# Five-layer graph network on one Trainium2 core: layer 0 sums twelve instead of eleven of its 25 chunks of nodes as dense strips

## The chip, the core and the metric

The kernel runs on one core of one Trainium2 chip. The metric is the device time of one launch in microseconds (us). A core has five engines that each work through a queue of their own in order: TensorE (PE in the profile, PEld is its loading of weights), VectorE (DVE), ScalarE (ACT), GpSimd (POOL) and SyncE (SP), which here only issues transfers. They signal each other by semaphores.

## What is computed

12,500 nodes with 128 features, 200,000 edges sorted by destination. The part of the reference that matters:

```
h = jnp.maximum(_layernorm(x), 0.0)
h = jnp.maximum(h @ enc_w1.T + enc_b1, 0.0) @ enc_w2.T + enc_b2
def step(h, w):                       # five times, w = conv_w[layer]
    m = h @ w
    agg = jax.ops.segment_sum(m[src], dst, num_segments=n_nodes)
    gi = agg @ gru_wih.T + gru_bih
    gh = h @ gru_whh.T + gru_bhh
    ...                               # r, z, n: the gates of a GRU
    return ((1.0 - z) * n + z * h, None)
h, _ = jax.lax.scan(step, h, conv_w)
h = jnp.maximum(h, 0.0)
out = jnp.maximum(h @ dec_w1.T + dec_b1, 0.0) @ dec_w2.T + dec_b2
return x + jax.nn.sigmoid(out)
```

Where the time goes is `segment_sum(m[src], dst)`: for each node the sum of the rows of its neighbours. The product with `conv_w` is folded into the weights of the GRU, so that the sum runs over rows of `h` itself (the "table", each row as a high and a low half of 128 numbers).

## The kernel before

**Two ways to sum.** The nodes are cut into 25 chunks of 512 (`CHUNK`; the last, chunk 24, has 256). A chunk's sums are made in one of two ways.

- *Gathered*: 8 groups of 64 nodes to a chunk, 8 tiles of 128 edges to a group. POOL gathers the source rows of each tile with an indirect DMA (`gather_half`, L1007; four buffers of one group, called slots), DVE makes the 0/1 matrices that say which edge goes to which node (`select`, L1501), PE multiplies them (`sum_group`, 8 matmuls, L1957), DVE adds the two halves (`combine`, L1532), PE transposes the result (`place_group`, L1964), and DVE adds it into the running sums (`add`, L1550).
- *Dense*: the chunk's sums are a product of the whole table (98 blocks of 128 rows, two halves, kept in `parts`) with the chunk's columns of the matrix of edge counts. This product is called a strip. The counts lie in memory as bytes (`adjacency`). A strip has 14 pieces of 7 blocks; SP loads each piece (`load_piece`, L755, into `raw`), ACT widens it to fp32 (`expand_unit`, L1201, into `counts`) and PE multiplies it (`sum_unit`, L2066). A piece is done in two units, of 4 and of 3 blocks: 28 units a strip, 8 and 6 matmuls in turn.

**The layers.** Layers 1 to 4 sum chunks 0 to 13 as strips (`DENSE_CHUNKS = 14`) and gather the other eleven. Layer 0 has fewer strips, `FIRST_DENSE`, since the counts of all 14 chunks are built while it runs: for each set of 16 nodes DVE writes one-hot matrices (`one_hots`, L1680 and L1683), PE multiplies them (`build_counts`, L2050, 4 matmuls), ACT copies the result out as bytes (`count_edges`, L1176), and SP stores them (L735). There are 448 sets, whatever `FIRST_DENSE` is. Layers 2 to 4 gather their first rows before the last chunk of the table is there, and add what comes of that chunk afterwards (`early`, `build_late`, `sum_late`); layer 0 does none of this.

**What sets the order in layer 0.** The class `Stage` computes a static plan. The unit of it is a step, one for each group that is gathered: `steps = GROUPS - dense * STEPS`, which is 196 - 8*11 = 108. Units of strips and sets of counts are dealt evenly over the steps:

```
214  def sets_to(self, step):
216      if step < FIRST_BUILT:
217          return -(-CHUNK_SETS * (step + 1) // FIRST_BUILT)
218      return min(SETS, CHUNK_SETS - (CHUNK_SETS - SETS) * (step + 1 - FIRST_BUILT) // (self.end - FIRST_BUILT))
220  def units_to(self, step):
222      all_units = self.dense * STRIP_UNITS
223      return max(0, min(all_units, -(-all_units * (step + 1 - FIRST_STRIP) // (self.end - FIRST_STRIP))))
```

`FIRST_BUILT` is 6, `FIRST_STRIP` 9, and `end` lies 7 steps before the last. So steps 0 to 8 build counts alone, steps 9 to 100 hold the 308 units and most sets, and the last 7 hold no unit of layer 0, but the first 7 pieces of layer 1's first strip. Every engine's `first_layer` walks the same plan; within a step units and sets alternate (`in_turn`), and pieces of the GRU of the chunks that are complete stand at fixed places between them (`gru_steps`, at the times of `spread_gru`, never less than 3 steps from one chunk to the next).

**Waits around the change.** In layer 0 `counts` is one buffer with a part for each of the two units of a piece: ACT widens unit n+2 when PE has used unit n. PE's `sum_unit` waits for `expanded`, `build_counts` waits for DVE's `hot` and for ACT's `counts_out` of the set two before, `sum_group` waits for the slot's gathers and for DVE. POOL gathers a group when PE has summed the group four before it.

## Time and profile before

| what | value |
|---|---|
| median of 3 runs | 5923.91 us (5899.05 to 5947.74) |
| the profiled execution: device time | 5913.29 us |
| the profiled execution: span, first to last instruction | 5911.6 us |
| PE busy in the span | 4913.8 us, 83% |
| ACT, POOL, DVE busy | 3795.1, 3505.2, 2157.2 us |
| granted clock of PE, mean | 0.91 |

A row "x <- y" of waits says that an instruction of the engine stood idle until y released it; "issue" and "remote" are waits whose releaser the profile does not resolve. Layer 0's steps run from about 177 to 1660 us of the span.

### The profile page before, as it was taken

How to read it: one execution, taken by the hardware profiler on the slowest of the kernel's cores; microseconds unless marked ns; L12 is line 12 of the kernel's file. 1: busy time of each engine (PE TensorE's matmuls, PEld its weight loads, DVE VectorE, ACT ScalarE, POOL GpSimd, SP SyncE). 2: the span in 40 equal slices, each digit the busy share in tenths (PEclk: the TensorE clock that was granted, in tenths of full speed). 3: DMA queues.
4: the chain of work that ended last, by engine and by line, in shares of the span. 5: the costliest groups of instructions: out<-in, count | busy, mean ns of one | idle time of the engine just before them, and what ended most of it. 6: DMA issues, size and time to landing. Idle time of an engine off the chain costs nothing.

```text
span 5911.6 us, 65286 instructions
## 1 busy us (share of the span) xinstructions
PE 4913.8 (83%) x21680; PEld 3661.3 (62%) x21680; DVE 2157.2 (36%) x5113; ACT 3795.1 (64%) x3018; POOL 3505.2 (59%) x3618
## 2 busy tenths in 40 slices
PE   5367868878878989987898898788989878989987
PEld 3255646555556666665676666566666656766665
DVE  7456756666522222222222222222222222222223
ACT  5256757767556667665676666566666756667674
POOL 3656655655455666665666666566666656656664
PEclk8579989999889999998999999899999989999998
DMA  6777867777866666675666667766666676666664
GB/s 204 237 217 217 243 201 222 232 221 223 251 194 189 196 199 206 204 251 185 186 204 198 196 201 225 229 192 200 206 201 194 216 241 185 192 184 189 194 187 126
DMA packets 712059, 1217.94 MB, mean 206 GB/s; under 512 B 283650, under 2 KB 442371, under 8 KB 711619
## 3 DMA queue, kind: packets, MB, share of 16 engines
q1 hardware_dynamic: 538976, 741.62, 41.2%
q0 software_dynamic: 172336, 470.52, 25.8%
q8 instruction: 176, 2.88, 0.2%
q10 hardware_dynamic: 434, 1.81, 0.1%
q14 instruction: 137, 1.11, 0.1%
HBM read 1017.20 MB, written 196.41 MB: 205 GB/s over the span
## 4 chain that ended last, share of the span: by engine, by line
PE 60%; another core or an unknown queue 13%; issue 9%; ACT 9%; DVE 7%; DMA 1%; DVEq 0%; POOL 0%; SPq 0%; ACTq 0%; POOLq 0%
PE strip_ps L2066 30%; PE four_ps L2066 11%; ACT counts L1201 6%; PE agg_ps L1957 3%; PE four_ps L1957 2%; PE r_ps L1973 2%; PE four_ps L2050 1%; ACT room L1176 1%; PE z_ps L1973 1%; PE four_ps L1980 1%; PE r_ps L1979 1%; PE z_ps L1979 1%; PE r_ps L1986 1%; DVE selection L1501 1%
## 5 line engine op out<-in xcount | busy, mean ns | idle before, releaser
L1007 POOL DMA_INDIRECT messages<-table,src_stage x3567 | 3458.1, 969 | 2299.7 <-issue 1029.7
L1201 ACT ACTIVATE counts<-raw 128x2048 fp32r<-128x2048 uint8 x1354 | 2237.2, 1691 | 1058.1 <-remote 546.6
L2066 PE MATMUL strip_ps<-counts,parts 128*128 128x512 f32 x9604 | 2567.6, 421 | 288.0 <-issue 141.2
L2066 PEld LDWEIGHTS strip_ps<-counts,parts 128*128 128x128 f32 x9604 | 1873.6, 199 | 847.6 <-issue 296.1
L1201 ACT ACTIVATE counts<-third_raw 128x2048 fp32r<-128x2048 uint8 (+1 forms) x522 | 860.2, 1689 | 379.6 <-remote 220.6
L2066 PE MATMUL four_ps<-counts,parts 128*128 128x512 f32 x3528 | 918.6, 416 | 114.2 <-issue 58.7
L2066 PEld LDWEIGHTS four_ps<-counts,parts 128*128 128x128 f32 x3528 | 691.1, 199 | 318.2 <-issue 107.9
L1501 DVE TENSOR_TENSOR selection<-agg_ps,dst_stage 128x1024 fp32r<-128x1024 bf16 x277 | 337.1, 1217 | 1139.7 <-remote 671.0
L1501 DVE TENSOR_TENSOR selection<-four_ps,dst_stage 128x1024 fp32r<-128x1024 bf16 (+1 forms) x172 | 207.8, 1208 | 1006.7 <-remote 536.9
L1176 ACT ACTIVATE room<-four_ps 128x784 uint16<-128x784 f32 x448 | 362.3, 820 | 220.6 <-remote 129.3
L1957 PE MATMUL agg_ps<-messages,selection 128*128 128x256 f32 x2211 | 351.3, 301 | 48.3 <-issue 30.5
L1957 PEld LDWEIGHTS agg_ps<-messages,selection 128*128 128x128 f32 x2211 | 299.9, 199 | 68.7 <-issue 35.7
L1957 PE MATMUL four_ps<-messages,selection 128*128 128x256 f32 x1356 | 218.6, 300 | 23.3 <-issue 23.1
L1532 DVE TENSOR_REDUCE rows<-agg_ps 128x128 f32<-128x256 f32 x277 | 116.6, 421 | 288.2 <-remote 212.0
L1957 PEld LDWEIGHTS four_ps<-messages,selection 128*128 128x128 f32 x1356 | 182.3, 197 | 40.2 <-issue 26.7
L1964 PE MATMUL agg_ps<-identity,rows 128*128 128x128 f32 x277 | 83.1, 300 | 101.5 <-DVE rows L1532 86.0
L1413 DVE TENSOR_TENSOR table_stage<-four_ps,table_stage 128x512 fp32r<-128x512 f32 (+1 forms) x75 | 51.0, 680 | 293.5 <-issue 173.8
L1532 DVE TENSOR_REDUCE rows<-four_ps 128x128 f32<-128x256 f32 x172 | 70.5, 410 | 226.7 <-remote 115.6
L1145 ACT ACTIVATE gate_n<-gate_r,b 128x512 f32<-128x512 f32 (+1 forms) x125 | 88.4, 707 | 94.8 <-DVE gate_r L1622 78.1
L2050 PE MATMUL four_ps<-room 128*128 128x196 bf16 x600 | 83.7, 266 | 50.8 <-ACT room L1176 32.1
L1973 PE MATMUL r_ps<-h_old,w 128*128 128x512 f32 (+1 forms) x200 | 113.2, 647 | 14.7 <-DMA h_old<-states 8.7
L2050 PE MATMUL four_ps<-third_raw,w 128*128 128x196 bf16 x596 | 84.0, 268 | 46.8 <-ACT room L1176 33.9
(242 smaller groups left out, 3736.0 us busy)
## 6 DMA issues: line engine op xcount, KB each, us to landing
raw<-adjacency SPq DMA_DIRECT2D x677, 448.0 KB
third_raw<-adjacency SPq DMA_DIRECT2D x261, 448.0 KB
adjacency<-room SPq DMA_DIRECT2D x112, 784.0 KB
parts<-table SPq DMA_DIRECT2D x35, 1792.0 KB
messages<-table,src_stage POOLq DMA_INDIRECT x3567
table<-table_stage SPq DMA_DIRECT2D x108, 512.0 KB
h_old<-states SPq DMA_DIRECT2D x120, 256.0 KB
states<-h_new SPq DMA_DIRECT2D x108, 256.0 KB
```

The lines of the kernel that those rows point to most:

```text
L1007: nc.gpsimd.indirect_dma_start(messages[:, slot, t, :, :].rearrange("p i f -> p (i f)").bitcast(F32), None, table[k.layer % 2][0:until, :] ...
L1145: nc.scalar.activation(gate_n[:, 0:n], pre_n[:, 0:n], ACT.Tanh, bias=b[:, B_IH + N:B_IH + N + 1]).then_inc(cand, 1)
L1176: nc.scalar.activation(eighth_counts[:, eighth % 2, :, j * SET_NODES // 2:(j + 1) * SET_NODES // 2].rearrange("p k (t d) -> p k t d", t=SE ...
L1201: nc.scalar.activation(to, raw_piece[:, :, a * EIGHTH:e * EIGHTH].rearrange("p q (k d) -> p k q d", d=EIGHTH), ACT.Copy).then_inc(expanded, 1)
L1501: ops.tensor_tensor(selection[:, s % 2, 0:n, :], on_each(cols_ps[k.agg_bank(s)].bitcast(BF16), n), along(dst_stage[:, at:at + n], ROWS), A ...
L1532: ops.tensor_reduce(rows[:, :], agg_ps[k.agg_bank(s)][:, 0:2 * H].rearrange("p (i f) -> p f i", i=2), AX_X, ALU.add).then_inc(combined, 1)
L1957: last = mm(agg_ps[k.agg_bank(s)][:, 0:2 * H], selection[:, s % 2, t, :], messages[:, slot, t, :, :].rearrange("p i f -> p (i f)"), start= ...
L1964: nc.tensor.transpose(placed_ps[k.agg_bank(s)], rows[:, :], identity[:, :]).then_inc(placed, 1)
L1973: mm(bank[:, 0:n], wblock(W_HH + gate), h[:, 0:n], start=True, stop=False)
L1979: mm(bank[:, 0:n], wblock(W_FOLD + gate), a[:, 0:n], start=False, stop=True).then_inc(gates_ps, 1)
L2050: last = mm(set_ps[m % 2][:, t, :], low_hot[m % HOTS][:, t, :], key_hot[m % HOTS][:, t, :], start=True, stop=True, skip_group_check=True)
L2066: last = mm(strip_banks[k.bank_of(i)], parts[:, block, half, :], counts[:, 0 if k.first else p % 2, at, :], start=(p == 0 and at == 0 and ...
```

## The change

One constant. Layer 0 sums chunk 11 as a strip and no longer gathers its edges.

```diff
 DENSE_CHUNKS = 14
-FIRST_DENSE = 11
+FIRST_DENSE = 12
```

`Stage(0)` computes the rest. There are 100 steps instead of 108 and 336 units instead of 308; `end` is 93 instead of 101, so that the units lie in 84 steps (9 to 92) instead of 92, exactly 4 to a step instead of 3 or 4. The 448 sets end in step 92 too: 4 or 5 to a step as before, but mostly 5. Behind the first, the 25 chunks' GRU steps stand 3 to 5 steps apart as before (most often 3 and 4 instead of 3 and 5). The last 7 steps are the same, and so are the plans of layers 1 to 4; only the numbers of the semaphores that they wait for move.

On PE, layer 0, step 68, in which PE has no piece of the GRU in either plan; `agg_ps` is a gathered group (the step begins with it), `four_ps` a set of counts, `strip_ps` a unit, `agg_ps<-identity` the transposition of the group. Before:

```order
L1957 MATMUL agg_ps<-messages,selection 128x256 x8
L2050 MATMUL four_ps<-w 128x196 x4
L2066 MATMUL strip_ps<-counts,parts 128x512 x8
L1964 MATMUL agg_ps<-identity,rows 128x128
L2050 MATMUL four_ps<-third_raw,w 128x196 x4
L2066 MATMUL strip_ps<-counts,parts 128x512 x6
L2050 MATMUL four_ps<-room 128x196 x4
L2066 MATMUL strip_ps<-counts,parts 128x512 x8
L2050 MATMUL four_ps<-w 128x196 x4
L1957 MATMUL agg_ps<-messages,selection 128x256 x8
```

The same step now:

```order
L1957 MATMUL agg_ps<-messages,selection 128x256 x8
L2050 MATMUL four_ps<-third_raw,w 128x196 x4
L2066 MATMUL strip_ps<-counts,parts 128x512 x8
L2050 MATMUL four_ps<-room 128x196 x4
L1964 MATMUL agg_ps<-identity,rows 128x128
L2066 MATMUL strip_ps<-counts,parts 128x512 x6
L2050 MATMUL four_ps<-w 128x196 x4
L2066 MATMUL strip_ps<-counts,parts 128x512 x8
L2050 MATMUL four_ps<-third_raw,w 128x196 x4
L2066 MATMUL strip_ps<-counts,parts 128x512 x6
L2050 MATMUL four_ps<-room 128x196 x4
L1957 MATMUL agg_ps<-messages,selection 128x256 x8
```

The step has four units and five sets where it had three and four; a transposition still stands behind the first third of them.

On ACT, the same step, which begins with the candidate gate of a chunk (`gate_n`); `counts` is the widening of a unit, `room` the copy of a set. Before:

```order
L1145 ACTIVATE gate_n<-gate_r,b 128x512
L1176 ACTIVATE room<-four_ps 128x98x8
L1201 ACTIVATE counts<-raw 128x2048
L1176 ACTIVATE room<-four_ps 128x98x8
L1201 ACTIVATE counts<-raw 128x1536
L1176 ACTIVATE room<-four_ps 128x98x8
L1201 ACTIVATE counts<-raw 128x2048
L1176 ACTIVATE room<-four_ps 128x98x8 x2
```

Now (the last of the copies belongs to the next step in both):

```order
L1145 ACTIVATE gate_n<-gate_r,b 128x512
L1176 ACTIVATE room<-four_ps 128x98x8
L1201 ACTIVATE counts<-raw 128x2048
L1176 ACTIVATE room<-four_ps 128x98x8
L1201 ACTIVATE counts<-raw 128x1536
L1176 ACTIVATE room<-four_ps 128x98x8
L1201 ACTIVATE counts<-raw 128x2048
L1176 ACTIVATE room<-four_ps 128x98x8
L1201 ACTIVATE counts<-raw 128x1536
L1176 ACTIVATE room<-four_ps 128x98x8 x2
```

ACT has one widening and one copy more between two candidate gates' places; they alternate as before.

## Rows read from the trace of the kernel before

**Rows 1.** The page: busy time, then slices of the span in fortieths.

```profile
PE 4913.8 (83%) x21680; PEld 3661.3 (62%) x21680; DVE 2157.2 (36%) x5113; ACT 3795.1 (64%) x3018; POOL 3505.2 (59%) x3618
PE   5367868878878989987898898788989878989987
DVE  7456756666522222222222222222222222222223
PEclk8579989999889999998999999899999989999998
```

**Rows 2.** Windows: us, busy us of each engine (instructions), granted clock, DMA share, GB/s.

```profile
177.00:333.00 156.00, 59.27 (x286) 42.90 (x286) 84.05 (x282) 36.79 (x46) 99.02 (x101) 0.53 0.78 235
333.00:1561.00 1228.00, 975.92 (x4939) 712.02 (x4940) 797.64 (x2472) 853.04 (x809) 719.64 (x733) 0.91 0.77 224
1720.00:5830.00 4110.00, 3618.75 (x15324) 2734.25 (x15323) 1089.61 (x1942) 2719.92 (x1954) 2524.04 (x2615) 0.93 0.65 201
```

**Rows 3.** Groups of PE, 333 to 1561 us: xcount, busy us, mean ns, idle before.

```profile
L2066 PE MATMUL strip_ps<-counts,parts 128*128 128x512 f32 x2156 | 649.8, 444 | 49.3 <-ACT counts L1201 30.1 <-issue 14.5 <-ACT strip_sum L1211 4.3
L1957 PE MATMUL agg_ps<-messages,selection 128*128 128x256 f32 x736 | 108.0, 289 | 1.3 <-issue 1.3
...
L1964 PE MATMUL agg_ps<-identity,rows 128*128 128x128 f32 x92 | 28.8, 314 | 46.4 <-DVE rows L1532 45.5 <-issue 0.9
```

**Rows 4.** Groups of ACT, the same stretch.

```profile
L1176 ACT ACTIVATE room<-four_ps 128x784 uint16<-128x784 f32 x402 | 325.5, 820 | 89.4 <-remote 61.5 <-PE four_ps L2050 21.0 <-issue 6.3
L1201 ACT ACTIVATE counts<-raw 128x2048 fp32r<-128x2048 uint8 x154 | 295.0, 1915 | 182.4 <-remote 78.6 <-PE strip_ps L2066 78.6 <-issue 24.6
L1201 ACT ACTIVATE counts<-raw 128x1536 fp32r<-128x1536 uint8 x154 | 229.1, 1488 | 92.4 <-PE strip_ps L2066 41.0 <-remote 35.1 <-issue 16.1
```

**Rows 5.** Group of POOL, the same stretch.

```profile
L1007 POOL DMA_INDIRECT messages<-table,src_stage x733 | 720.8, 983 | 511.9 <-PE agg_ps L1957 204.3 <-issue 197.0 <-remote 110.6
```

**Rows 6.** Waits of PE, the same stretch: us in total, times, longest.

```profile
PE z_ps L2019 <- ACT gate_z L1135: 66.3, 21, 5.8
PE four_ps L2050 <- ACT room L1176: 55.7, 40, 9.8
...
PE r_ps L2008 <- DVE table_stage L1413: 20.2, 3, 10.5
```

**Rows 7.** Timeline of PE inside a step: start us, duration.

```profile
920.87 2.10 PE L2066 MATMUL strip_ps<-counts,parts 128*128 128x512 f32 x8
922.80 0.27 PE L1964 MATMUL agg_ps<-identity,rows 128*128 128x128 f32 x1
922.91 0.50 PE L2050 MATMUL four_ps<-w 128*128 128x196 bf16 x4
923.20 1.64 PE L2066 MATMUL strip_ps<-counts,parts 128*128 128x512 f32 x6
924.68 0.51 PE L2050 MATMUL four_ps<-third_raw,w 128*128 128x196 bf16 x4
...
929.40 1.11 PE L1957 MATMUL agg_ps<-messages,selection 128*128 128x256 f32 x8
930.34 0.60 PE L1899 MATMUL r_ps<-identity,h_new 128*128 128x128 f32 x4
```

**Rows 8.** Windows of PE's gathered groups alone (L1957), steps without units.

```profile
177.00:333.00 156.00, 22.40 (x88) 19.68 (x88) 0.53 0.78 235
```

**Rows 9.** Group of DVE, 333 to 1561 us.

```profile
L1501 DVE TENSOR_TENSOR selection<-agg_ps,dst_stage 128x1024 fp32r<-128x1024 bf16 x92 | 111.7, 1214 | 0.4
```

**Rows 10.** DMA of that stretch: queues (packets, MB, share of 16 engines), issues.

```profile
q1 hardware_dynamic: 228678, 178.90, 51.1%
q0 software_dynamic: 35046, 95.73, 25.5%
...
raw<-adjacency SPq DMA_DIRECT2D x154, 448.0 KB
```

## The prediction

> **What bounds the kernel now.** I read the page's slices first. DVE stands at 5 to 7 tenths until the eleventh slice and at 2 after it [rows 1]: the counts are built there, so this is layer 0, the only layer that the change plans anew. Then one window over the stretch in which layer 0's strips lie, 333 to 1561 us. It holds 736 matmuls of gathered groups, which is 92 groups of 8, and 2156 of strips, which is 308 units of 7 on average [rows 3]: the steps 9 to 100, each 1228/92 = 13.35 us. Busy there: PE 975.9 us (79%), ACT 853.0 (69%), DVE 797.6 (65%), POOL 719.6 (59%), the DMA engines 77% [rows 2]. None is full, so I asked each engine whom it waits for. PE waits 1.3 us in all before the gathered groups [rows 3]: the gather is never late. POOL is idle 204.3 us for PE's sum of a group and 110.6 us for a releaser not resolved; another 197.0 us is its own pause between two issues [rows 5]. So POOL has room, and PE's group frees its slots. ACT's widenings stand idle 182.4 + 92.4 us, most of what is resolved for PE's units [rows 4]. PE in turn waits 49.3 us before units, 46.4 before transpositions [rows 3], 66.3 for the gates, 55.7 for copies of sets, 20.2 for the table [rows 6]. That is a loop of short waits around PE, with PE the fullest. I take PE to be the bound and its idle 252.1 us (1228 - 975.9) to be waits that belong to particular work, not a fixed tax.
>
> **The change, part by part.** The sum is made against the profiled execution, 5913.3 us of device time; the median of the runs is 10.6 us above it.
>
> *The added strip on PE.* 28 units, 14 of 8 and 14 of 6 matmuls. At full clock a unit of 8 starts at 920.87 and what follows starts at 922.80, so it holds PE 1.93 us; one of 6 holds it 923.20 to 924.68, 1.48 us [rows 7]: 1.705 us on average, less than their printed 2.10 and 1.64, since ends overlap the next start. Over the whole stretch the printed busy time of a unit is 649.8/308 = 2.11 us [rows 3], 1.128 times the 1.87 of these two, as some run at the half clock. So a unit costs 1.705 x 1.128 = 1.92 us, and 28 cost 53.9 us.
>
> *The removed groups on PE.* 8 groups: 0.94 us each (929.40 to 930.34) at full clock [rows 7], by the ratio of the stretch's mean to this one's, 1.174/1.11, 0.99 us; a transposition holds PE 0.11 us (922.80 to 922.91) [rows 7]. 8 x 1.10 = 8.8 us. If nothing overlapped, it would be 8 x (108.0 + 28.8)/92 = 11.9 us [rows 3].
>
> *Waits.* Those at a transposition go with the step: 46.4/92 = 0.50 us, 8 of them 4.0 us. Those before a unit come with the unit: 49.3/308 = 0.16 us, 28 of them 4.5 us [rows 3]. Those for gates and table (66.3 + 20.2 us) hang on the 25 chunks and those for sets (55.7 us) on the 448 sets [rows 6], whose number stays: nothing.
>
> Sum: 53.9 - 8.8 - 4.0 + 4.5 = +45.6 us, rounded to +45.
>
> *The other engines.* ACT gets 14 x (1.915 + 1.488) = 47.6 us more [rows 4]. Its work in the stretch becomes 901 of some 1273 us, 71%: costed at nothing, as it lies beside PE's units; without that cover it is the 47.6 us in place of PE's 53.9, not on top. POOL loses 64 gathers of 0.983 + 0.27 us of pause, 80 us [rows 5]; they lie beside PE now, so this gives nothing. If POOL were the bound it would give all 80. DVE loses 8 selections of 1.21 us, 9.7 us [rows 9], also beside PE. DMA: 64 gathers out of 733 are 8.4 MB of the 95.7 MB of the software queue [rows 10], its share of the time 0.255 x 1228 x 64/733 = 27 us. In come 14 pieces of 448 KB, 6.4 MB; at the stretch's mean of 224 GB/s at a share of 0.77 [rows 2] a megabyte takes 3.4 us of all engines, so 22 us. The two cancel. SP issues one load of a piece more every second unit, and the stores of counts and the loads of old states come in fewer and longer steps, with the same number in total; no queue is moved past another. The wait that gets tighter is ACT's for its half of `counts`: behind it in ACT's queue stand the copy of the next set (PE's next set but one waits for it) and the gates.
>
> *Steps 0 to 8 and the last 7.* The same, to a set or two: nothing. The counts of chunk 11 are built by step 79 and its strip begins in step 86; before, chunk 10's were there at step 78 and its strip began at 92. Seven steps are left, so no piece waits for its store. Layers 1 to 4: the plan is the same, nothing.
>
> *The bounds.* From below: all of PE's idle time goes by the step, 252.1/92 = 2.74 us, and 8 steps give back 21.9 us: 53.9 - 8.8 - 21.9 = +23. From above: all of it goes by the unit, 252.1/308 = 0.82 us: 28 x 2.74 - 8.8 = +68. I take +45, since PE's own row puts only 49.3 us of its idle at units [rows 3] and 46.4 at steps; the rest belongs to neither.
>
> *The clock.* PE's granted clock was 0.91 in the stretch, and 0.93 in layers 1 to 4, where PE was busy 3618.75 of 4110 us, 88% [rows 2]. In the changed stretch it would be busy about 1021 of 1273 us, 80%, hardly more than the 79% of now; so I put no gain on it. If it rose to 0.93 all the same, PE's work would shrink by 0.91/0.93, 22 us off +45.
> The Trainium skill ("TensorE: Matmul & The Clock Gate", Part 1) says that the throttled state is the default and that activity releases it, so that a denser PE holds full speed. By that rule the change gets back part of what it costs, +23 in place of +45; the two windows agree in direction (0.93 at 88% busy, 0.91 at 79%).
>
> **The rivals.**
>
> *A: a unit costs more than PE's time for it (slower, +68 us).* `counts` is single in layer 0, one part for each half of a piece. ACT widens in 1.915 us, PE uses it, ACT may widen again; with a set's copy of 0.82 us between [rows 4] the loop of a half is 1.92 + 1.93 us and the copies. Where four units instead of 3.35 must go through in a step, the hand-over and not the matmuls would pace it, and PE's idle time comes with each unit. For it: ACT's idle of 274.8 us at widenings, whose resolved part is mostly PE's units. Against: PE itself waits only 30.1 us for `counts`. It decides from the point where ACT's queue between two widenings of a half exceeds PE's. Price as above: 5913.3 + 68 = 5981, on the median's basis 5992.
>
> *B: the step is the unit of time (faster, -107 us).* If the chain of a gathered group set the step (gather, sum, combine, transpose, add), 8 steps less would be 8 x 13.35 = 107 us less and the units would be hidden: about 5812. For it: the steps before the strips hold no unit at all and last just as long: 88 matmuls, 11 groups, in 156 us, 14.2 us each [rows 8]. POOL's work and pauses, 720.8 + 197.0 = 917.8 us, fill 75% of the stretch [rows 5]. Against: PE never waits for messages, POOL waits for PE. The early steps also run at a clock of 0.53 and with the table being loaded [rows 2]. The break-even is at a fixed part of the step of 28 x 1.92/8 = 6.7 us; PE's work and waits for a step add up to 1.10 + 0.50 us.
>
> *C: the waits and the clock give it back (no change, about +5 us).* The idle time goes by the step (+23) and the clock rises to 0.93 (-22): +1 to +10, 5914 to 5929. For: PE's idle time is scattered, and a fuller step leaves less of it; the clock did stand higher where PE was fuller. Against: both halves must hold at once.
>
> *D: the change does something else than said.* The order of PE shows the 28 units and the 8 groups gone, so no chance is given to it.
>
> **How the numbers follow.** The forecast, PE's own time for the strip less that of the groups, has 0.57; A 0.21; C 0.15; B 0.07. The forecast's +45 is 5958 on the profiled execution and 5969 on the median; I give the middle, 5963. About 1%, 59 us, is what a measurement of this kernel can tell from no change. The forecast's own range is +23 to +68 with the spread of medians of a dozen us, so a sixth of it lies over the 1%, and most of A: slower 0.57/6 + 0.21 = 0.30. Faster by 1% is B alone, 0.07. The rest is 0.63. The range reaches from C on a fast run, 5899 + 5 = 5904, to A on the high side, 5947.7 + 57 = 6005, and leaves out B and the edges, together some 2 in 10.
>
> **What would show it right or wrong.** In the changed profile, over the stretch from the first to the last strip of layer 0: 336 units and 84 groups in about 1228 + 45 = 1273 us, 15.2 us a step; PE busy about 1021 us; idle before units about 54 us, before transpositions 42; POOL's wait for PE's sums well above 204 us; clock 0.91; layers 1 to 4 unchanged. A is right if PE's idle time grows by over 20 us and stands before units, with ACT as releaser. C is right if the clock reads 0.93 and PE's idle time shrinks to about 230 us. B is right if the step keeps to about 13.4 us. The prediction is wrong if the time between the start of layer 1 and the end moves by more than the change in layer 0, or if PE's groups begin to wait for messages.

## The result, and the profile after

The changed kernel takes 5859.89 us (median of 17 runs, 5840.88 to 5905.58) where the kernel before takes 5920.83 us (17 runs, 5896.51 to 5968.44). The ratio is 0.9901, 95% interval 0.9876 to 0.9927: about 1%, 61 us, faster. The prediction said 45 us slower, and its range began at 5904 us. It was wrong in sign.

The profiled execution of the changed kernel took 5900.95 us of device time (span 5899.2 us), 12 us less than the one of before. Its page, busy time and slices:

```profile
PE 4939.4 (84%) x21804; PEld 3667.8 (62%) x21804; DVE 2144.2 (36%) x5083; ACT 3837.9 (65%) x3047; POOL 3457.9 (59%) x3554
PE   5368888888689899887888898789889878998987
DVE  7466666666322222231222222222222222222223
PEclk8579999999899999988999999889999989999998
```

Against [rows 1], PE stands at 8 tenths through almost all of layer 0, where it changed between 7, 8 and 6 before, and the clock row shows hardly any 8 there. Now the windows: the steps without units, the stretch of layer 0's strips, and layers 1 to 4 (columns as in [rows 2]).

```profile
177.00:335.00 158.00, 58.24 (x290) 42.76 (x290) 84.74 (x287) 37.42 (x47) 97.75 (x100) 0.53 0.76 228
335.00:1508.00 1173.00, 995.02 (x5060) 723.41 (x5060) 782.98 (x2438) 896.36 (x837) 674.76 (x674) 0.94 0.80 235
1665.00:5820.00 4155.00, 3636.14 (x15344) 2737.19 (x15343) 1092.34 (x1944) 2722.62 (x1953) 2525.03 (x2613) 0.93 0.65 199
```

The stretch has 336 units and 84 groups, as forecast, but takes 1173 us where the forecast had 1273: 13.96 us a step against 13.35 before. PE's busy time rose by 19.1 us (975.9 to 995.0), its idle time fell by 74.1 us (252.1 to 178.0): together the 55 us that the stretch became shorter. The first gathered group of layer 1 starts at 1596.98 us, against 1655.8 before, 59 us earlier. In these two executions what follows (layers 1 to 4) then took 46 us longer than before, with the same programs. A second profiled execution of the changed kernel (`after_again` in the experiments below) started layer 1 at 1592.48 us and had a span of 5815.9 us, 83 us less than this one. So the 46 us are spread between executions, and the medians' 61 us fit the 59 us of layer 0.

PE's groups and waits in the stretch, to be held against [rows 3] and [rows 6]:

```profile
L2066 PE MATMUL strip_ps<-counts,parts 128*128 128x512 f32 x2352 | 704.3, 441 | 45.5 <-ACT counts L1201 28.7 <-issue 10.6 <-ACT strip_sum L1211 4.7
L1957 PE MATMUL agg_ps<-messages,selection 128*128 128x256 f32 x672 | 98.9, 290 | 0.0
L1964 PE MATMUL agg_ps<-identity,rows 128*128 128x128 f32 x84 | 23.7, 282 | 0.0
```

```profile
PE z_ps L2019 <- ACT gate_z L1135: 43.1, 21, 5.6
PE four_ps L2050 <- ACT room L1176: 36.9, 31, 3.6
PE strip_ps L2066 <- ACT counts L1201: 28.7, 22, 5.9
PE four_ps L2050 <- DVE w L1683: 25.7, 8, 5.0
...
PE four_ps L2050 <- DVE room L1683: 11.3, 5, 4.3
```

28 units more made PE's strip work 54.5 us longer (649.8 to 704.3). The forecast had 53.9. Yet the time didn't rise: the 46.4 us of idle time before transpositions are gone, the 20.2 us for the table are gone, the waits for gates fell by 23.2 us and those for copies of sets by 18.8 us. Waits of sets for DVE's one-hot matrices (`w`, `room`) are nearly new, 37.0 us against 1.1. Nothing in the kernel of before gives these waits to the 8 removed steps alone. They fell in the 84 steps that stayed.

ACT and POOL in the same stretch, to be held against [rows 4] and [rows 5]:

```profile
L1176 ACT ACTIVATE room<-four_ps 128x784 uint16<-128x784 f32 x401 | 324.9, 819 | 27.0 <-PE four_ps L2050 18.0 <-remote 7.4 <-issue 1.6
L1007 POOL DMA_INDIRECT messages<-table,src_stage x674 | 676.1, 1003 | 498.5 <-PE agg_ps L1957 268.3 <-issue 179.8 <-remote 50.4
```

The word to look at is "remote", a releaser that the trace didn't resolve. Before set copies it stood for 61.5 us and now for 7.4; before POOL's issues for 110.6 us and now for 50.4. One more view shows it best, DVE's waits before it combines the two halves of a gathered sum. First the kernel before (333 to 1561 us), then the changed one (335 to 1508 us):

```profile
DVE rows L1532 <- remote: 103.2, 34, 5.4
...
DVE rows L1532 <- PE agg_ps L1957: 43.3, 25, 3.6
```

```profile
DVE rows L1532 <- PE agg_ps L1957: 21.1, 16, 2.8
DVE rows L1532 <- remote: 4.5, 3, 2.2
```

What can be late for the combination is PE's sum. Before, DVE waited 103.2 us for it, 34 times, at moments when PE's sum stood as finished in the record. Not all such waits went: DVE's before the one-hot matrices, which hang on PE's sets, have 110.0 us of "remote" before and 100.8 after.

**What the wait is.** POOL's issues in the kernel before, the first of each batch of 8 (start us, duration, and what it waited for):

```profile
946.16 0.95 POOL L1007 DMA_INDIRECT messages<-table,src_stage  x1 [2.08 <-PE agg_ps L1957]
...
958.60 0.95 POOL L1007 DMA_INDIRECT messages<-table,src_stage  x1 [2.43 <-remote]
...
970.98 0.95 POOL L1007 DMA_INDIRECT messages<-table,src_stage  x1 [1.86 <-remote]
...
983.30 0.95 POOL L1007 DMA_INDIRECT messages<-table,src_stage  x1 [2.57 <-remote]
...
995.92 0.95 POOL L1007 DMA_INDIRECT messages<-table,src_stage  x1 [2.82 <-remote]
```

The batches start 12.44, 12.38, 12.32 and 12.62 us apart. Each but the first was released by one of PE's sums, the sum of the group four before its own. These four sums start 13.76, 10.14 and 14.02 us apart:

```profile
953.06 1.20 PE L1957 MATMUL agg_ps<-messages,selection 128*128 128x256 f32 x8
...
966.82 1.11 PE L1957 MATMUL agg_ps<-messages,selection 128*128 128x256 f32 x8
...
990.98 1.11 PE L1957 MATMUL agg_ps<-messages,selection 128*128 128x256 f32 x8
```

(The third of the four, at 976.96, stands below.) An irregular chain of work releases something that runs like a clock. And inside one step of the same kernel, all engines, 976 to 984 us:

```profile
976.96 1.19 PE L1957 MATMUL agg_ps<-messages,selection 128*128 128x256 f32 x8
...
979.78 0.95 POOL L1007 DMA_INDIRECT messages<-table,src_stage  x1 [0.30 <-issue]
...
982.60 0.42 DVE L1532 TENSOR_REDUCE rows<-agg_ps 128x128 f32<-128x256 f32 x1 [3.14 <-remote]
...
983.08 0.47 PE L1964 MATMUL agg_ps<-identity,rows 128*128 128x128 f32 x1 [2.93 <-DVE rows L1532]
```

PE's sum ends at 978.15. POOL is in the middle of a batch, whose eighth issue ends at 980.73. DVE starts to combine at 982.60, 4.45 us after the sum and 1.87 us after the batch; PE waits 2.93 us for it; POOL starts its next batch at 983.30. So the signal of PE's sum reached DVE only 1.87 us after POOL had stopped issuing, and POOL went on still later. (The Trainium skill, "Perfetto Trace Analysis", section "Per-engine timelines", says that the end of a TensorE instruction in a trace is an estimate, and that its semaphore update follows later, outside the record. The trace agrees in direction: here the reader starts 4.45 us after the recorded end.)

Where two batches stand back to back, the delay grows. The kernel before, 814 to 827 us (POOL issues from before 805 to 821.93 without a gap above 0.31 us):

```profile
815.73 2.10 PE L2066 MATMUL strip_ps<-counts,parts 128*128 128x512 f32 x8
...
820.98 0.95 POOL L1007 DMA_INDIRECT messages<-table,src_stage  x1 [0.31 <-issue]
822.58 1.48 ACT L1201 ACTIVATE counts<-raw 128x1536 fp32r<-128x1536 uint8 x1 [7.27 <-remote]
...
824.66 1.05 DVE L1680 TENSOR_SCALAR room<-w,room 128x196 bf16<-128x196 f16 x4 [8.79 <-remote]
...
826.90 2.08 PE L2008 MATMUL r_ps<-h_old,w 128*128 128x512 f32 x2 [9.07 <-DVE table_stage L1413]
```

ACT, DVE and PE all stand for 7 to 9 us until POOL pauses. The forecast had booked the 9.07 us as a wait for the table.

Over the whole stretch I compared, from the trace's semaphore events, the time of the update behind each sum with the recorded end of the sum and with POOL's batches. Before, 49 of 92 sums end while POOL issues. 45 of these are signalled more than 0.5 us late, 3.1 us in the mean, and 41 of them only after the batch. A few do come through inside a batch, and then POOL goes on to its next batch without a pause: 8 times in the stretch 16 issues stand in a row. Of the 43 sums that end between batches, 31 are signalled at once (0.01 us in the median). In the changed kernel 17 of 84 sums end inside a batch, and all 17 are late. The median time from one batch's start to the next is 12.57 us before, of which the 8 issues and their pauses are 8 x 1.26 = 10.1.

The changed kernel's first issues of each batch, in the same part of layer 0:

```profile
953.70 0.95 POOL L1007 DMA_INDIRECT messages<-table,src_stage  x1 [1.60 <-PE agg_ps L1957]
...
966.62 1.17 POOL L1007 DMA_INDIRECT messages<-table,src_stage  x1 [2.98 <-PE agg_ps L1957]
...
984.36 0.95 POOL L1007 DMA_INDIRECT messages<-table,src_stage  x1 [7.74 <-PE agg_ps L1957]
...
997.14 1.21 POOL L1007 DMA_INDIRECT messages<-table,src_stage  x1 [2.79 <-remote]
```

Here the batches are 12.92, 17.74 and 12.78 us apart, and POOL truly waits for PE, once for 7.74 us.

**Theory G**, which the experiments test: the batch of 8 issues, with the signals of PE's sums that mostly stay away until it is over, is a floor of some 12.4 us under a step of 13.35 us. A step taken away gives back 13.35 us, and PE's work that is put into the others fills time that was idle anyway. **Its main rival F** is the forecast's own model: PE's work sets the time, each microsecond of it counts, and the gain has another reason (**P**: the transposition, which stands at a third of a step's work, moved later with four units a step, away from its wait).

### The profile page after: what moved, and what is told of

Its sections match the earlier page's. It is cut to its first block, busy times and chain, and to the rows that moved or that the text cites. A ratio compares the mean times of both kernels' runs of the same rounds, so it can differ in the third digit from the quotient of the medians.

```text
span 5899.2 us, 65442 instructions
## 1 busy us (share of the span) xinstructions
PE 4939.4 (84%) x21804; PEld 3667.8 (62%) x21804; DVE 2144.2 (36%) x5083; ACT 3837.9 (65%) x3047; POOL 3457.9 (59%) x3554
## 4 chain that ended last, share of the span: by engine, by line
PE 62%; issue 11%; another core or an unknown queue 10%; ACT 10%; DVE 5%; DMA 1%; DVEq 0%; SPq 0%; ACTq 0%
PE strip_ps L2066 31%; PE four_ps L2066 12%; ACT counts L1201 7%; PE agg_ps L1957 3%; PE four_ps L1957 2%; PE four_ps L2050 2%; ACT room L1176 2%; PE r_ps L1973 1%; PE z_ps L1973 1%; PE r_ps L1979 1%; PE r_ps L1986 1%; PE z_ps L1979 1%; PE four_ps L1980 1%; PE four_ps L1899 1%
## 5 line engine op out<-in xcount | busy, mean ns | idle before, releaser
L1007 POOL DMA_INDIRECT messages<-table,src_stage x3503 | 3410.8, 974 | 2331.0 <-issue 1005.0
L1201 ACT ACTIVATE counts<-raw 128x2048 fp32r<-128x2048 uint8 x1382 | 2283.3, 1692 | 1008.1 <-remote 517.5
L2066 PE MATMUL strip_ps<-counts,parts 128*128 128x512 f32 x9800 | 2623.5, 420 | 303.1 <-issue 144.1
L2066 PEld LDWEIGHTS strip_ps<-counts,parts 128*128 128x128 f32 x9800 | 1899.7, 198 | 884.0 <-issue 315.7
L1501 DVE TENSOR_TENSOR selection<-agg_ps,dst_stage 128x1024 fp32r<-128x1024 bf16 (+1 forms) x269 | 327.3, 1217 | 1205.3 <-remote 696.0
L1957 PE MATMUL agg_ps<-messages,selection 128*128 128x256 f32 x2147 | 348.1, 304 | 56.5 <-issue 36.7
L1957 PEld LDWEIGHTS agg_ps<-messages,selection 128*128 128x128 f32 x2147 | 295.8, 201 | 79.8 <-issue 44.8
L1957 PE MATMUL four_ps<-messages,selection 128*128 128x256 f32 x1356 | 221.5, 302 | 37.2 <-issue 36.9
L1957 PEld LDWEIGHTS four_ps<-messages,selection 128*128 128x128 f32 x1356 | 184.4, 198 | 56.4 <-issue 43.0
L1126 ACT ACTIVATE gate_r<-r_ps,b_rz 128x512 f32<-128x512 f32 (+1 forms) x100 | 67.2, 672 | 95.2 <-remote 34.1
```

What stands on the lines that cost most here:

```text
L1007: nc.gpsimd.indirect_dma_start(messages[:, slot, t, :, :].rearrange("p i f -> p (i f)").bitcast(F32), None, table[k.layer % 2][0:until, :] ...
L1126: nc.scalar.activation(gate_r[:, 0:n], r_ps[:, 0:n], ACT.Sigmoid, bias=b_rz[:, R:R + 1]).then_inc(gates_rz, 1)
L1201: nc.scalar.activation(to, raw_piece[:, :, a * EIGHTH:e * EIGHTH].rearrange("p q (k d) -> p k q d", d=EIGHTH), ACT.Copy).then_inc(expanded, 1)
L1501: ops.tensor_tensor(selection[:, s % 2, 0:n, :], on_each(cols_ps[k.agg_bank(s)].bitcast(BF16), n), along(dst_stage[:, at:at + n], ROWS), A ...
L1957: last = mm(agg_ps[k.agg_bank(s)][:, 0:2 * H], selection[:, s % 2, t, :], messages[:, slot, t, :, :].rearrange("p i f -> p (i f)"), start= ...
L2066: last = mm(strip_banks[k.bank_of(i)], parts[:, block, half, :], counts[:, 0 if k.first else p % 2, at, :], start=(p == 0 and at == 0 and ...
```

## The experiments

Ratios are to the kernel before, timed on the same chip in the same session, with 95% intervals. The median of before was 5873.24 us in the first session (chip 11), 5857.98 in the second (chip 1), 5915.69 in the third (chip 3) and 5922.45 in the last (chip 4), so medians of different sessions aren't compared. Ratios of different sessions can't be held against each other to better than about 0.9% either, as one kernel below shows that was measured in two of them. Small differences are therefore read within a session, or from the length of layer 0's stretch in the profiled executions.

### Where the transposition stands

The first kernel moves the transposition later in the kernel of before, to the place that it has in a step of the changed one.

```
-                    place_at = len(work) // 3
+                    place_at = min(3, len(work) - 1)
```

> The kernel before (11 strips) with PE's transposition of a group behind three units or sets of its step in place of two. Theory P (the change moved the transposition behind one more item in most steps, so that DVE's combine is covered): PE's 46.4 us of idle before transpositions fall to under 10, the stretch of the strips from 1228 to about 1185 us, the time by about 0.7%. Theory S (a step has a fixed length that units hide in; fewer steps is the gain): no change of the stretch, within 10 us. Theory C (clock): the granted clock of the stretch stays at 0.91 and so does the time.

Measured: 5864.07 us, ratio 0.9983 (0.9955 to 1.0011). PE's idle time before transpositions fell from 46 to 19 us and came back before sets and units. The stretch:

```profile
335.00:1560.00 1225.00, 978.56 (x4940) 705.49 (x4938) 794.69 (x2464) 851.51 (x808) 723.62 (x734) 0.91 0.77 225
```

It is 3 us shorter, and DVE's unresolved wait before combinations was still there (89.7 us, 33 times). P falls. A wait that is bought off in one place stands up in the next, as it does when something else holds the loop.

The second kernel moves it earlier in the changed kernel (`place_at = min(2, len(work) // 3)`), and was run again in the last session.

> The changed kernel (12 strips) with the transposition behind two items of its step again. Theory P: idle before transpositions comes back, 0.5 us in each of 64 steps, and the stretch grows from 1173 to about 1205 us; the gain over the kernel before falls from 1.0% to about 0.4%. Theory S: still 1.0% faster than before.

> The changed kernel with the transposition behind two items of its step. First call: 0.985 of before. If that stands, it beats the changed kernel (0.990 to 0.993) by 0.5%; if it was the spread between runs, 0.990.

Measured: 5772.45 us, ratio 0.9848 (0.9811 to 0.9884) the first time, 5880.10 us, 0.9936 (0.991 to 0.9961) the second. The intervals don't meet, though it is the same kernel: 0.9% lies between two sessions, more than the intervals say. Only the second, of 12 runs against 6, agrees with the changed kernel's own ratios (0.9901 and 0.9931), so I don't call it a better version. What made the first faster is open. Theory P wanted it back at about 0.996; neither measurement gives that.

### Ten strips instead of eleven or twelve

```
-FIRST_DENSE = 11
+FIRST_DENSE = 10
```

> FIRST_DENSE = 10: 116 steps, 280 units, 2.8 a step. Theory S: 8 steps of about 13 us more and 28 units less that cost little: about 1% slower than the kernel before, as the change was 1% faster. Forecast of before (units by PE's time): 45 us faster. Theory P: steps of 7 items as before, so no change from placing, and the forecast's sign.

Measured: 5922.79 us, ratio 1.011 (1.0076 to 1.0144). The change works backwards as well: 28 units less and 8 groups more cost 1.1%. The stretch, and DVE's wait for the sums in it:

```profile
335.00:1640.00 1305.00, 960.17 (x4802) 702.35 (x4801) 811.04 (x2497) 810.49 (x778) 781.63 (x789) 0.87 0.74 214
```

```profile
DVE rows L1532 <- remote: 140.4, 45, 5.4
```

With 10, 11 and 12 strips the stretch has 100, 92 and 84 steps:

| strips | us a step | PE busy a step | DVE's unresolved wait, total |
|---|---|---|---|
| 10 | 1305/100 = 13.05 | 960.2/100 = 9.60 | 140.4 |
| 11 | 1228/92 = 13.35 | 975.9/92 = 10.61 | 103.2 |
| 12 | 1173/84 = 13.96 | 995.0/84 = 11.85 | 4.5 |

With 1.01 us more of PE's work a step is 0.30 us longer, with the next 1.24 us another 0.61 us. F would have had about the whole of it each time. (PE's work a step is its busy time at the clock of that run, which rises down the table.) A plan with 13 strips wasn't tried, since the plan's rule on the distance of GRU steps doesn't allow one.

### Work taken away from PE

In the changed kernel, every fourth unit of layer 0 does only its last matmul.

```
-                for at in range(a, e):
+                light = k.first and (p * len(UNITS) + u) % 4 == 3
+                for at in range(e - 1 if light else a, e):
...
-                    for half in range(2):
+                    for half in range(1 if light else 0, 2):
```

> The changed kernel, in whose layer 0 every fourth unit (one of 6 matmuls) does its last matmul alone; ACT still widens it. Left out is a part of layer 0's sums. It prices PE's work in a unit: 84 units lose 5 matmuls of 6. Forecast of before (PE is the bound, 1.92 us a unit): 84 x 1.4 = 118 us less than the changed kernel's stretch of 1173 us. Theory S (units hide in the step): under 40 us less.

Measured: 5788.16 us, ratio 0.9865 (0.9815 to 0.9915). In the same session the full twelve strips, with the transposition early, had 0.9848.

```profile
335.00:1490.00 1155.00, 917.81 (x4641) 657.40 (x4640) 780.04 (x2431) 893.23 (x837) 667.81 (x670) 0.91 0.80 238
```

PE's busy time fell by 77 us, the stretch by 18 (the expectations were 118 for F, under 40 for a step that hides units). The step is 1155/84 = 13.75 us with 10.93 us of PE's work, about what eleven strips had in 13.35 us.

The sharper form thins out just as many units as a strip has: in the changed kernel every twelfth unit, 28 in all, does one matmul on PE and widens one block on ACT. Every twelfth unit is one of the short ones, of 6 matmuls, so 5 x 28 = 140 matmuls go where a strip has 196. What is left of the change is the removal of 8 groups and 56 matmuls of the strip. By the forecast's price of a short unit, 1.48 x 1.128 = 1.67 us, five sixths of 28 of them are 39 us; the 54 us of the expectation are too many.

```
+                if k.first and (i * STRIP_UNITS + p * len(UNITS) + u) % 12 == 11:
+                    a = e - 1
...
-                for at in range(a, e):
+                light = k.first and (i * STRIP_UNITS + p * len(UNITS) + u) % 12 == 11
+                for at in range(e - 1 if light else a, e):
```

> The changed kernel, in which every twelfth unit of layer 0, 28 in all, does its last matmul alone on PE and widens one block on ACT: the 8 groups removed and hardly any strip added. Part of layer 0's sums is left out. Theory G: the added strip costs little where it fills the time of POOL's batch, so this is 0.5 to 25 us faster than the changed kernel (0.987 to 0.990 of before). Forecast of before: 28 x 1.9 = 54 us faster than the changed kernel (0.981).

Measured: 5874.86 us, ratio 0.993 (0.9898 to 0.9963). The whole change has 0.9901 (0.9876 to 0.9927) and 0.9931 (0.9887 to 0.9976), from other sessions. In the same session the full twelve strips with the transposition early had 5880.10 us: 5 us more, where F wants 39. The stretch, against 1173 us of the changed kernel and 1171 in its second profile:

```profile
332.00:1495.00 1163.00, 962.97 (x4915) 697.13 (x4916) 782.33 (x2433) 869.13 (x835) 673.83 (x670) 0.94 0.80 235
```

PE's busy time is 32 and 35 us less, the stretch 10 and 8 us. So the removal of the groups, with under a third of the strip's matmuls put in, already gives the whole gain, and the rest of the strip costs some 10 us at most, by the stretches. G's range was 0.5 to 25 us.

### The same with a batch of half the length

If POOL's batch is the floor, halving it must take the floor away. In this pair POOL gathers 4 of the 8 tiles of a layer 0 group, and PE multiplies each of the 4 twice, so that its work stays. (Shown in part: the counts of the gathers' semaphores follow `loads_of` too, and of the last two lines only the operand is shown.)

```
+def loads_of(layer, c, s):
+    n = tiles_of(c, s)
+    return (n + 1) // 2 if layer == 0 else n
...
-                    for t in range(tiles_of(c, s)):
+                    for t in range(loads_of(k.layer, c, s)):
...
-messages[:, slot, t, :, :]
+messages[:, slot, t // 2 if k.first else t, :, :]
```

With 11 strips:

> The kernel before, in whose layer 0 POOL gathers 4 tiles of a group in place of 8, and PE multiplies each of the four twice (PE, DVE and ACT do the same work as before; layer 0's gathered sums are other ones than the reference's). Theory G (POOL's batch of 8 issues, 10 us, holds back PE's signals after the sum of a group, so that a step can't be shorter than about 12.4 us): the batch is 5 us, the hold is gone, the stretch of the strips falls from 1228 us by 100 us or more. Theory W (waits at fixed places inside a step are covered better when the step is fuller): POOL doesn't matter, the stretch stays within 20 us. Forecast of before (PE is the bound): the same as W.

With 12 strips:

> The same on the changed kernel. Theory G: without POOL's floor the units cost PE's time, as the prediction had it, so 12 strips are slower than 11 in this pair by about 45 us (20 to 60). Theory W: 12 strips stay about 60 us faster than 11.

Measured: 5526.33 us with 11 strips, ratio 0.9419 (0.9375 to 0.9463); 5550.89 us with 12, ratio 0.948 (0.9433 to 0.9526). The batch that nobody on PE ever waited for [rows 3] was worth 332 us. And the order of the two plans turns round: on half batches the twelfth strip makes the kernel 24.6 us slower, where on whole batches it makes it 61 us faster. The intervals of the two overlap, so by them the size is loose; the stretch of layer 0's strips in the two profiles says the same. It lies at other times than before, as the steps ahead of it became shorter too. With 11 and with 12 strips:

```profile
283.00:1222.00 939.00, 893.87 (x4937) 671.83 (x4937) 785.25 (x2463) 843.49 (x807) 368.48 (x364) 0.99 0.84 242
```

```profile
284.00:1249.00 965.00, 928.15 (x5044) 685.72 (x5045) 775.67 (x2428) 886.61 (x836) 332.67 (x335) 1.00 0.82 238
```

With 11 strips the stretch fell from 1228 us to 939, with the same number of matmuls. With 12 it is 26 us longer, for 34 us more of PE's busy time; G had 20 to 60 us. PE is 95% and 96% busy in them, against 79%, at a clock of 0.99 and 1.00. The waits with no releaser found, which sum up to 513 us over DVE, ACT and POOL in the stretch of before and to 248 us in that of the changed kernel, are 0 and 0.8 us. Now PE is the bound, as the forecast had it for the kernel before. The steps without units, 156 us before [rows 2], take 106 us:

```profile
177.00:283.00 106.00, 54.52 (x279) 39.70 (x280) 85.41 (x290) 38.57 (x48) 44.58 (x47) 0.56 0.96 282
```

One thing isn't separated here: half the issues are also half the gathered bytes. Against the DMA engines as the floor speaks that in the kernel before nobody waits for them in the stretch (PE never for gathered rows, ACT 0.6 us in all for a loaded piece), and that their busy share is higher, 0.84, where the stretch is shorter.

### Work added to PE, on whole and on half batches

The kernel of before does the last matmul of each layer 0 unit twice. That is 308 matmuls, 72 us of PE's time by the expectation.

```
+                        if k.first and at == e - 1 and half == 1:
+                            mm(strip_banks[k.bank_of(i)], parts[:, block, half, :], counts[:, 0, at, :], start=False, stop=False)
                         last = mm(strip_banks[k.bank_of(i)], ...
```

> The kernel before, in whose layer 0 every unit's last matmul is done twice (308 matmuls of 128x512 more; the strips' sums are other ones than the reference's). That is PE's part of an added strip and a half, with no group taken away. At 0.235 us each it is 72 us of PE time. Theory G (POOL's batch with its hold of PE's signals sets the step): hidden for the most part, under 30 us. Forecast of before (PE is the bound): 72 us slower.

> The same 308 matmuls on h_half11, where the batch is half as long. Theory G: now they cost their time, 50 to 80 us more than h_half11 (0.942 of the kernel before goes to about 0.953).

Measured: on whole batches 5950.37 us, ratio 1.0065 (1.0041 to 1.0088), which is 38 us (24 to 52) for the 72. On half batches 5643.54 us, ratio 0.9535 (0.9502 to 0.9568) where the same kernel without the matmuls had 0.9419 in another session: 1.16%, 68 us for the 72, loose by some 30 us and more. The stretches in the profiles, on whole batches (1228 us without the matmuls) and on half batches (939 us without):

```profile
332.00:1546.00 1214.00, 1029.05 (x5236) 762.70 (x5237) 795.32 (x2463) 850.08 (x806) 720.47 (x731) 0.93 0.78 226
```

```profile
286.00:1267.00 981.00, 952.26 (x5240) 727.94 (x5241) 788.09 (x2463) 848.05 (x807) 366.86 (x364) 1.00 0.81 231
```

PE is busy 53 and 58 us longer. On half batches the stretch is 42 us longer. On whole batches it isn't longer at all, but this execution, of 5880.91 us, is also the fastest of its kernel by 62 us, so where the 38 us of the other four lie isn't known. With the floor gone PE's work costs most or all of its time, so the forecast's price of the strip was about right for a kernel with a faster POOL. With the floor in place it costs half or less. By the medians that is more than G's "under 30", and more than the twelfth strip cost: G has the sign and the order of the two right and this size wrong. The added matmuls stand in every unit, so steps without room get them too; that is argued, not shown. DVE's unresolved wait stayed too (104.5 us, 37 times), so it isn't the mere amount of PE's work that makes it go.

### The wait that starts a batch

POOL starts a batch when PE has signalled a sum. Here it waits for DVE's combination of that sum instead, in all five layers.

```
-                    wait(pool, summed, c * STEPS + (k.group + s - SLOTS + 1))
+                    wait(pool, combined, c * STEPS + (k.group + s - SLOTS + 1))
```

With 11 strips:

> The kernel before, with POOL waiting for DVE's combine of the group four before (combined) in place of PE's sum of it (summed). Theory G1 (PE's signals are held since the semaphore is one that POOL itself waits for): the hold is gone, 100 us or more faster. Theory G2 (the hold comes from POOL issuing, whatever it waits for): no change within 0.4%, and the waits for PE with no releaser found stay. W: no change.

With 12:

> The same on the changed kernel. G1: faster than the changed kernel, but by less than x_comb11 gains, so that the order of 11 and 12 strips turns around or closes. G2 and W: as the changed kernel, about 1% faster than before.

Measured: 6165.06 us, ratio 1.052 (1.0472 to 1.0569) with 11; 6057.81 us, ratio 1.0352 (1.0288 to 1.0415) with 12. None of the expectations had a slower kernel. DVE's unresolved wait is there as before (94.9 us, 32 times), though POOL waits for another semaphore: the hold doesn't come from the two of them waiting for one. That much of G2 holds, its "no change" doesn't. A later start of each batch costs 307 us over all layers. The stretches are 1287 us with 11 strips, 59 more than before, and 1192 with 12; so in the profiles about three quarters of the loss lie in layers 1 to 4. PE hardly waits for gathered rows in the stretch either (1.7 us with 11 strips), so a later batch costs time though nobody waits for what it brings. In both pairs of stretches 12 strips are ahead, here by 95 us of the 107 between the medians, which is near rival B's price for 8 steps. Why it is more than on the batches of before is argued, not shown: the loop through POOL is longer and hides more.

### A wait inside the batch

If a single wait let PE's signals through, a wait that is always true would do in the middle of the batch (changed kernel, beside the changed kernel again).

```
+                        if t == GT // 2:
+                            pool.wait_ge(edges_loaded, 16 * N_EDGE_LOADS)
```

> The changed kernel, in which POOL has a wait that is always true in the middle of every batch of 8 issues. If PE's signals are released whenever POOL's queue comes to a semaphore wait, the hold is halved and layer 0's stretch falls from about 1170 by 50 us or more, and layers 1 to 4 get faster too. If they are released only when POOL really stands still, nothing changes.

> The changed kernel once more, with a profile of its own on the same chip as the three others: 0.990 of the kernel before. Theory G: PE's granted clock in the stretch again 0.93 or more, sums that fall into a batch of POOL again fewer than half.

Measured: 5880.92 us, ratio 0.9934 (0.9907 to 0.9961) with the wait; 5876.44 us, 0.9931 (0.9887 to 0.9976) for the changed kernel itself. The time alone can't decide much, since in the changed kernel few sums end inside a batch. The signals can: with the wait 18 sums end inside a batch, and 17 of them are still signalled only after it. A wait that is already met doesn't let them through. The second measurement confirms the result. It has 25 of 84 sums inside a batch, all 25 late, and this stretch:

```profile
330.00:1501.00 1171.00, 997.92 (x5046) 725.05 (x5047) 780.03 (x2433) 892.11 (x835) 666.16 (x670) 0.93 0.79 233
```

### Is it the reading of gathered rows

PE may itself be late, held while it reads rows next to those that are being written. Here, in the kernel of before, PE multiplies selections by selections in layer 0 and doesn't read `messages` (of the line only the operand is shown).

```
-messages[:, slot, t, :, :]
+(selection[:, s % 2, 0:2, :] if k.first else messages[:, slot, t, :, :])
```

> The kernel before, in whose layer 0 PE multiplies the selections by other selections in place of the gathered rows (same shapes, same waits; layer 0's gathered sums are others). If PE's reading of the rows that POOL's queue fills is what is held, the hold vanishes: layer 0 at least 60 us faster. If it is PE's signals or its wait for the gathers, whatever is read, no change within 0.5%.

Measured: 5926.17 us, ratio 1.0019 (0.9986 to 1.0053). No change, and in its profile 44 sums end inside a batch, of which 42 are signalled late: the reading isn't the cause. The profiled execution was an odd one, with a mean clock of 0.821 where the kernel's other nine had 0.905 to 0.912. Its stretch is a test of its own:

```profile
334.00:1565.00 1231.00, 1037.23 (x4934) 735.76 (x4935) 795.60 (x2463) 853.03 (x808) 722.99 (x733) 0.79 0.77 224
```

At a clock of 0.79 in place of 0.91 PE needs 61 us more for as many matmuls as before, and the stretch is 3 us longer (1231 against 1228). F would have had the 61.

## Why the prediction was wrong, step by step

*"I take PE to be the bound and its idle 252.1 us to be waits that belong to particular work, not a fixed tax."* This is the step that failed. It failed at the reading of POOL: the forecast saw POOL 59% busy, saw no wait of PE for messages, and wrote "So POOL has room". But of a step of 13.35 us POOL needs 10.1 us for 8 issues with their pauses, and 12.4 to 12.6 from start to start, because the sum's signal, which releases the next batch, mostly doesn't reach POOL or DVE while the batch lasts. Its 110.6 us of "remote" [rows 5] and ACT's 61.5 + 78.6 + 35.1 us [rows 4] stood in the rows, and the forecast left them as unresolved; on half batches they are gone. Shown: the regular starts of the batches, the sum at 978.15 with its reader at 982.60, the 332 us from halving the batch with the order of the two plans turned round, and the gain standing when most of the strip's work is taken out again.

*"POOL loses 64 gathers ... so this gives nothing. If POOL were the bound it would give all 80."* The second sentence was the one to follow. 8 steps are 8 x 13.35 = 107 us; the 84 that are left became 0.61 us longer, 51 us; the sum is -56 us, the stretch's -55.

*The strip, +53.9 us.* As busy time of PE it was right, 54.5 us. As time of the kernel it was near 0, at most some 10 us by the thinned units. The steps did become 0.61 us longer, but they stay long when the strip's work on PE is taken out again (13.75 us with a quarter of the units thinned, 1163/84 = 13.85 with 28 thinned). What else is in fewer steps now is the 448 sets and the GRU's pieces, whose number stays; which of them makes the 0.61 us is open. In a kernel with half batches work like the strip's cost 68 of 72 us by the medians and 42 by the stretches.

*The removed groups, -8.8 us.* PE's records for them fell by 108.0 - 98.9 = 9.1 us and by 5.1 us of transpositions. What 8 groups cost in this kernel was the period of POOL's batches, not the 1.10 us of PE.

*Waits, -4.0 and +4.5 us.* Those at transpositions went to zero (-46.4 us, not -4.0), those before units fell by 3.8 us in place of rising by 4.5, and the 20.2 us for the table, booked as belonging to the chunks, went too; one of its three waits, that of 9.07 us, is the stall behind two batches in a row shown above.

*The other engines.* ACT's added 47.6 us were hidden, as said: its widenings grew by 47.4 us (524.1 to 571.5) and its idle time before copies fell by 62.4. Steps 0 to 8 were the same (156 and 158 us), and so were the programs of layers 1 to 4.

*The clock.* "No gain" was wrong: the granted clock in the stretch went from 0.91 to 0.94, and to 0.87 with ten strips. Of PE's other matmuls, whose number hardly changed, 21 us went (54.5 - 9.1 - 5.1 would have made +40.3, the busy time rose by 19.1). Over five plans the clock goes with PE's busy share of the stretch: 0.87 at 74% busy, 0.91 at 79%, 0.94 at 85%, 0.99 at 95%, 1.00 at 96%. The rule of the Trainium skill that the forecast quoted ("TensorE: Matmul & The Clock Gate", Part 1, activity releases the throttle) agrees with these in direction. One execution doesn't: that of `s_sel11` had 0.79 at 84% busy, and no run here shows why.

*The rivals.* B was the right one in kind: the step is the unit of time, its floor (some 12.4 us) is above the break-even of 6.7 us that the forecast had worked out, and the row that it named for B, 14.2 us a step where no unit stands at all [rows 8], was a strong one: on half batches that stretch fell from 156 to 106 us. Its price of 107 us is what the steps gave, before they grew by 51. The forecast dismissed it with "PE never waits for messages, POOL waits for PE", which a ring four groups deep makes true as long as POOL keeps up in the mean. A is refuted: ACT's hand-over of `counts` cost 28.7 us against 30.1. C had one half right (the clock), and its idle time of 230 us became 178.

## What to carry to other kernels

Before you price work on the fullest engine, look whether some other engine starts its batches at a steady distance while the work around them is irregular: that distance may be the floor of the step, even if nobody ever waits for what the batches bring. Idle time put down to an unresolved releaser deserves one look at the timeline, above all at which engine stops just before it ends. And where it is unclear whether work on an engine costs anything, add some that changes nothing, once as the kernel is and once with the suspected floor lowered; here the same matmuls cost 38 us and 68, of 72. And measure one kernel in two sessions, on two chips, before you trust a difference of half a per cent: here the same kernel gave 0.985 and 0.994.

## What the runs showed of the hardware

- While GpSimd issues a batch of 8 indirect DMAs (0.95 us and a pause of 0.30 us each), the signals of PE's sums mostly aren't seen by DVE and GpSimd until the batch is over: of 49 sums that end inside one, 45 are signalled late, by 3.1 us in the mean. DVE waited 103.2 us in the stretch for them, 34 times. Signals of PE's sets are held in part as well (all "remote" waits of DVE before one-hot matrices together 110.0 us, 100.8 in the changed kernel), and where two batches stand together waits of 8.79 us on DVE and 9.07 us on PE occur. In the changed kernel, where sums mostly end between batches, 4.5 us are left of the wait for sums.
- With batches of 4 issues hardly any of this is left: "remote" waits of DVE, ACT and GpSimd fell from 513 us to 0 in the stretch, and no sum ends inside a batch.
- It doesn't depend on which semaphore GpSimd waits for, nor on whether PE reads the gathered rows, and a wait inside the batch that is already met doesn't end it. What holds the signals, or whether it is PE's own completion that is late, stays open. Batches of other lengths than 8 and 4, and real pauses inside one, weren't tried.
- Making the batches' start wait for a later signal, in all layers, cost 5.2% of the kernel, though PE hardly waited for gathered rows.
